# Attention value products as 64x32 TensorE tiles into two banks, and TensorE's head loop unrolled

## What was changed

Each value product is split by its 128 keys into two of 64 keys, as 64x32 tiles; keys 0 to 63 accumulate in bank 6 and keys 64 to 127 in bank 7, for every head. `copy_out` copies bank 6 and then adds bank 7. Both banks now serve every head, so the first value product of a head waits for the copy of the head before (`s_oT`). `turn_out` writes to bank 4, which `pair_scores` also uses, so the first pair of a head waits for the division of the head before (`s_out`). `pair_scores` begins in block 2, no longer in block 1, and `turn_max` moves from block 10 to 11. In the last head the projection's steps sit in blocks 2 to 9, no longer 0 to 7. TensorE's loop over six heads is written out in its code.

```diff
@@ -40,7 +40,7 @@
 SINH_TERMS = 14
 SR = (DH - 1) * H // 2
 LOADS_K, LOADS_Q = 6, 2
-G_FIRST, G_TURN = 1, 10
+G_FIRST, G_TURN = 2, 11
 X1_POOL = 2
 OUT_POOL = 7
 OUT_ROOT = 10
@@ -153,8 +153,8 @@
         s_k = [sem(f"s_k{n}") for n in range(3)]
         s_half, s_gsum, s_vhead, s_gps, s_gmax, s_shT, s_shrow, s_shift = map(
             sem, ("s_half", "s_gsum", "s_vhead", "s_gps", "s_gmax", "s_shT", "s_shrow", "s_shift"))
-        s_scores, s_exp, s_pv, s_oT, s_otr, s_rden, s_out = map(
-            sem, ("s_scores", "s_exp", "s_pv", "s_oT", "s_otr", "s_rden", "s_out"))
+        s_scores, s_exp, s_pv, s_oT0, s_oT, s_otr, s_rden, s_out = map(
+            sem, ("s_scores", "s_exp", "s_pv", "s_oT0", "s_oT", "s_otr", "s_rden", "s_out"))
 
         e_token, e_tr, e_trc, e_wo, e_woc, e_ss = map(sem, ("e_token", "e_tr", "e_trc", "e_wo", "e_woc", "e_ss"))
         e_bn0, e_clip, e_bn, e_norm, e_x1, e_bn1 = map(sem, ("e_bn0", "e_clip", "e_bn", "e_norm", "e_x1", "e_bn1"))
@@ -886,12 +886,14 @@
 
             def copy_out(g, m):
                 dve.wait_ge(s_pv, g * KB + KB)
-                nc.vector.tensor_copy(oT[:, m % 2, :], ps[:, 6 + m % 2, :]).then_inc(s_oT, 1)
+                nc.vector.tensor_copy(oT[:, m % 2, :], ps[:, 6, :]).then_inc(s_oT0, 1)
+                dve.wait_ge(s_oT0, g + 1)
+                nc.vector.tensor_tensor(oT[:, m % 2, :], oT[:, m % 2, :], ps[:, 7, :], ALU.add).then_inc(s_oT, 1)
 
             def divide(g, m):
 
                 dve.wait_ge(s_otr, g + 1)
-                tokens = ps[:, 6 + m % 2, :].rearrange("p (j c i) -> p j c i", j=CB, c=QC)
+                tokens = ps[:, 4, :].rearrange("p (j c i) -> p j c i", j=CB, c=QC)
                 nc.vector.reciprocal(rden[:, m % 2, :, :], tokens[:, :, :, DH:DH + 1].rearrange("p j c o -> p j (c o)")
                                      ).then_inc(s_rden, 1)
                 dve.wait_ge(s_rden, g + 1)
@@ -906,9 +908,8 @@
                 sum_groups(g + 1, m + 1, loaded)
                 if not first:
                     copy_out(g - 1, m - 1)
+                    divide(g - 1, m - 1)
                 for pair in range(PAIRS):
-                    if pair == 1 and not first:
-                        divide(g - 1, m - 1)
                     max_pair(g + 1, m + 1, pair)
                 set_shift(g + 1, m + 1, 4)
 
@@ -924,8 +925,8 @@
 
 
             copy_out(HEADS - 2, 0)
+            divide(HEADS - 2, 0)
             turned(0)
-            divide(HEADS - 2, 0)
             for c in range(BC):
                 if c > 0:
                     turned(c)
@@ -1177,6 +1178,8 @@
                     pe.wait_ge(s_shrow, g)
 
                 pe.wait_ge(s_gmax, (g + 1) * PAIRS + pair)
+                if pair == 0:
+                    after(pe, s_out, g - 1)
                 for half in range(2):
                     row = half * HALF
                     last = nc.tensor.matmul(ps[:, 4 + half, :],
@@ -1240,21 +1243,27 @@
                 if kb == 0:
                     pe.wait_ge(s_vhead, g + 1)
 
-                for c in range(QC):
-                    last = nc.tensor.matmul(ps[c * VW:(c + 1) * VW, 6 + m % 2, :], v_head[:, m % 2, kb, :],
-                                            probs[:, kb % 4, c * CT:(c + 1) * CT], start=(kb == 0), stop=(kb == KB - 1))
+                if kb == 0:
+                    after(pe, s_oT, g)
+                for half in range(2):
+                    keys = slice(half * HALF, (half + 1) * HALF)
+                    for c in range(QC):
+                        last = nc.tensor.matmul(ps[c * VW:(c + 1) * VW, 6 + half, :], v_head[keys, m % 2, kb, :],
+                                                probs[keys, kb % 4, c * CT:(c + 1) * CT], start=(kb == 0),
+                                                stop=(kb == KB - 1))
                 last.then_inc(s_pv, 1)
 
             def turn_out(g, m):
 
                 pe.wait_ge(s_oT, g + 1)
                 for j in range(CB):
-                    last = nc.tensor.transpose(ps[:, 6 + m % 2, j * P:(j + 1) * P],
+                    last = nc.tensor.transpose(ps[:, 4, j * P:(j + 1) * P],
                                                oT[:, m % 2, j * P:(j + 1) * P], ident_sb[:, :])
                 last.then_inc(s_otr, 1)
 
             def turn_attention(c):
                 pe.wait_ge(e_token, c + 1)
+                pe.wait_ge(s_out, HEADS - 1)
                 after(pe, e_trc, c)
                 after(pe, e_woc, 2 * min(c, BC))
                 transposes(c % 2, e_tr)
@@ -1289,22 +1298,23 @@
                         pair_scores(g + 1, m + 1, kb - G_FIRST)
                     if kb == G_TURN and not last:
                         turn_max(g + 1, m + 1, 4)
-                    if last and kb < 2 * BC:
+                    if last and 2 <= kb < 2 * BC + 2:
                         if kb % 2 == 0:
-                            turn_attention(kb // 2)
+                            turn_attention(kb // 2 - 1)
                         else:
-                            out_product(kb // 2, 4)
+                            out_product(kb // 2 - 1, 4)
 
             pe.wait_ge(s_clipped, 4 * CHUNKS)
             pe.wait_ge(s_root, CHUNKS)
             pe.wait_ge(s_vcopy, 2 * CHUNKS)
             scores(0, 0, 0, 0)
             head(0, 0, True, False, loads_of(1, LOADS_Q))
-            with pe.Fori(0, (HEADS - 2) // 6) as i:
+            for i in range((HEADS - 2) // 6):
                 for n in range(1, 7):
                     head(i * 6 + n, n, False, False, i * (2 * 16 * LOADS_Q) + loads_of(n + 1, LOADS_Q))
             head(HEADS - 1, 1, False, True, 0)
             weigh(HEADS - 1, 1, KB - 1)
+            pe.wait_ge(e_woc, 2 * BC)
             turn_out(HEADS - 1, 1)
 
             def turn_tokens(c):
```

## The program it belongs to

```python
v = _log_map(mu, x)                          # x is layer-normalised first
q = proj_h(v @ Wq.T)                         # clip, and a time-like component per head
k = proj_h(v @ Wk.T)
vv = jnp.transpose((v @ Wv.T).reshape(B, T, h, dh), (0, 2, 1, 3))
sc = (-jnp.einsum('bhqi,bhki->bhqk', q[..., :1], k[..., :1])
      + jnp.einsum('bhqc,bhkc->bhqk', q[..., 1:], k[..., 1:])) / dh ** 0.5
at = jax.nn.softmax(sc, axis=-1)             # 32 (batch, head) pairs of 2048 x 2048
out = jnp.einsum('bhqk,bhkc->bhqc', at, vv)
out = jnp.transpose(out, (0, 2, 1, 3)).reshape(B, T, d)
attn = _project(_exp_map(mu, out @ Wo.T))
x = x + _layernorm(attn)
x = x + _layernorm(ffn(_layernorm(x)))       # sigmoid gate and squared-relu products, 256 wide
```

## Baseline

| | before |
|---|---|
| median of three runs | 1389.91 us |
| the profiled execution's own time | 1392.25 us |
| its span in the profile | 1390.5 us |
| TensorE matmul busy | 1205.7 us (87%) |
| ScalarE busy | 1151.5 us (83%) |
| VectorE busy | 643.7 us (46%) |
| exponentials of the scores (L533) | 1024 of 1021 ns, 973.8 us |
| value products (L1244) | 4096 records, 552.7 us of TensorE |
| mean granted clock of TensorE | 0.968 |

### Profiler output for the unedited kernel

How to read it: one execution, slowest core, us unless ns; L and a number is a source line. 1 busy time by engine, 2 the same in 40 slices (tenths; PEclk the granted TensorE clock), 3 DMA queues, 4 the chain that set the end, 5 groups by cost and what they waited for, 6 DMA issues and landing times.

```text
span 1390.5 us, 23058 instructions
## 1 busy us (share of the span) xinstructions
PE 1205.7 (87%) x7776; PEld 371.6 (27%) x7776; DVE 643.7 (46%) x1148; ACT 1151.5 (83%) x1390; POOL 124.7 (9%) x140
## 2 busy tenths in 40 slices
PE   0897589999989999989999899999899999987795
PEld 0443222222211222212222112222122222445563
DVE  5663234433333344434333333444333333498988
ACT  3563269999998999989999989999999999557472
POOL 3232120000000000000000000000000002130113
PEclk9999899999999999999999999999999999989997
DMA  5122210000010100000000101000000000000003
GB/s 176 46 74 69 82 40 24 24 24 24 24 32 19 33 29 29 24 24 23 23 24 23 30 20 34 29 28 24 24 23 24 23 23 1 1 1 1 0 16 106
DMA packets 31186, 45.08 MB, mean 32 GB/s; under 512 B 4663, under 2 KB 22967, under 8 KB 31095
## 3 DMA queue, kind: packets, MB, share of 16 engines
q1 hardware_dynamic: 31095, 43.73, 10.6%
HBM read 31.00 MB, written 12.58 MB: 31 GB/s over the span
## 4 chain that ended last, share of the span: by engine, by line
ACT 34%; issue 29%; PE 19%; DVE 12%; ACTq 2%; SPq 2%; DMA 1%; POOL 1%; DVEq 0%; POOLq 0%
ACT work L533 31%; PE ps L1244 6%; PE ps L1233 4%; PE ps L1132 3%; PE ps L1125 3%; DVE stats L653 3%; DVE work L1018 1%; PE ps L1252 1%; DVE v_sb L979 1%; DVE y_sb L979 1%; ACTq L530 1%; DMA k_parts<-parts 1%; DVE y_sb L697 1%; PE ps L1118 1%; PE ps L1152 1%
## 5 line engine op out<-in xcount | busy, mean ns | idle before, releaser
L533 ACT ACTIVATE work<-ps 128x1024 f32<-128x1024 f32 x1024 | 973.8, 1021 | 54.2 <-PE ps L1233 44.9
L1244 PE MATMUL ps<-work,v_head 128*32 128x512 f32 x4096 | 552.7, 612 | 0.5 <-ACT work L533 0.5
L1233 PE MATMUL ps<-q_three,k_three 64*128 64x512 f16 x2048 | 400.2, 389 | 72.7 <-ACT work L533 40.9
L790 DVE TENSOR_REDUCE group_max<-ps 128x2 f32<-128x1024 f32 x248 | 303.8, 1225 | 204.1 <-PE ps L1182 204.1
L1233 PEld LDWEIGHTS ps<-q_three,k_three 64*128 64x128 f16 x2048 | 97.9, 92 | 651.1 <-ACT work L533 602.0
L889 DVE COPY square<-ps 128x512 f32<-128x512 f32 x32 | 22.1, 691 | 308.9 <-PE ps L1244 308.9
L1244 PEld LDWEIGHTS ps<-work,v_head 128*32 128x32 f32 x4096 | 80.9, 108 | 131.7 <-issue 126.9
L318 POOL TENSOR_TENSOR v_head<-v_sb,one_col 128x256 f32<-128x256 f32 x32 | 19.6, 612 | 929.2 <-PE ps L1244 929.2
L1182 PE MATMUL ps<-group_sums,q_three 48*128 48x512 f16 x496 | 95.0, 380 | 0.0
L1118 PE MATMUL ps<-ident_sb,token 128*128 128x128 f32 x192 | 29.1, 301 | 53.5 <-DVE token L751 38.1
L441 ACT ACTIVATE square<-work 120x512 f32<-120x512 f32 x32 | 20.1, 628 | 54.9 <-DVE work L759 54.8
(11 more groups left out here) (148 smaller groups left out, 834.1 us busy)
## 6 DMA issues: line engine op xcount, KB each, us to landing
k_three<-k_parts SPq DMA_DIRECT2D x64, 128.0 KB
q_three<-q_parts SPq DMA_DIRECT2D x64, 128.0 KB
x_sb<-in_x SPq DMA_DIRECT2D x8, 512.0 KB, 8.6
k_three<-k_parts SPq DMA_DIRECT2D x64, 64.0 KB
out<-y_sb SPq DMA_DIRECT2D x8, 512.0 KB, 2.9
q_parts<-parts SPq DMA_DIRECT2D x16, 240.0 KB, 2.4
k_parts<-parts SPq DMA_DIRECT2D x16, 240.0 KB, 2.4
k_three<-k_parts SPq DMA_DIRECT2D x64, 60.0 KB
```

The lines of the kernel that those rows point to most:

```text
L533: nc.scalar.activation(probs[:, kb % 4, :].rearrange("p (f a q) -> p f a q", f=2, a=2)[:, :, half, :], ps[:, half * 2:half * 2 + 2, :], AC ...
L790: nc.vector.tensor_reduce(group_max[:, m % 2, :, pair], ps[:, 4:6, :], AX_X, ALU.max).then_inc(s_gmax, 1)
L1233: last = nc.tensor.matmul(ps[:, half * 2 + n, :], kT[m % 3][rows, kb * P:(kb + 1) * P], qT[m % 3][rows, half * CT:(half + 1) * CT], start= ...
L1244: last = nc.tensor.matmul(ps[c * VW:(c + 1) * VW, 6 + m % 2, :], v_head[:, m % 2, kb, :], probs[:, kb % 4, c * CT:(c + 1) * CT], start=(kb ...
```

## Forecast, written ahead of the run

The prediction took ScalarE's back-to-back exponentials to bound the heads, with little TensorE slack. It summed 1389.9 - 17.3 (loop) + 7.5 (heads) + 4 (last head) = 1384 us, range 1370 to 1404.

## On the chip

New time over old: 1.0094, so slower.

The changed kernel takes 1403.01 us (four runs, 1402.82 to 1403.55) against 1390.14 us for the kernel before in the same comparison: a ratio of 1.0094 with a 95% interval of 1.0077 to 1.0111. It is slower by 0.9%.

A forecast was written before the change was run, and what follows sets the result against it.

The forecast's parts named there:

- The gain of the written-out loop: TensorE's loop jumps: writing the loop out removes ScalarE's idle time at four jumps, 18.4 us less four ordinary gaps, saving 17.3 us.
- The cost per head: First value product of each head waits for VectorE's copy and add: 0.25 us more per head, 7.5 us over 30 heads.
- a delay of 0.76 us: Scores behind a head's first value product come 0.76 us later; ScalarE idles about 0.65 and 0.15 us, against 0.29.
- better case: Two 64-row forms in a row change over quicker on TensorE, so product and wait start earlier; gap about 0.4 us.
- The eight small tiles should run side by side as the four do, in about 1.06 us: Value products on TensorE: eight small tiles run side by side like the four before, in about 1.06 us.
- about 0.1 us of slack: TensorE behind ScalarE's exponentials: whatever delays one score product by more than about 0.1 us is paid.
- The last head: Last head: 3.5 us from VectorE's copy to the root's table load becomes idle time; with the longer last copy 4 us.
- The named way to the other side: Twice the matmuls and weight loads make each value product 0.2 us longer, costing about 1 us per head, ending near 1407 us.

## Afterwards

### Why the direction of the prediction was wrong

**What slowed the kernel.** TensorE waits at the start of every head. The change spreads one head's output over both PSUM banks that took turns before, so the first value product of the next head can't start until VectorE has copied one bank and added the other. TensorE works in order, and the scores that ScalarE needs next stand behind that product. The profile of the changed kernel puts 24.3 us of TensorE's idle time on the add. With the add left out (half the keys missing from the output) a head went from 31.84 to 31.12 us and the kernel to 1380.9 us. With copy and add kept, 128x32 tiles in even and odd blocks' own banks, and the copy one block earlier, so that TensorE no longer waits for the add ahead of the next scores, a head took 30.77 us and the kernel 1369.2 us, against 31.59 us and 1394.9 us for the same tiles with the wait. The wait is 0.82 us per head, about 24 us over the 29 heads between two marks in the trace. Together with the smaller tiles (0.25 us per head) it cost more than the written-out loop gave.

**The gain of the written-out loop: right.** The forecast was 17.3 us from the idle time of ScalarE at four jumps. With TensorE's loop written out and nothing else the kernel took 1372.7 against 1392.5 us, and the same 29 heads 898.8 instead of 917.4 us. At each of the four jumps TensorE did nothing for 3.2 to 3.7 us, and after three of them it came back at the lower clock (0.57 on the mean of 6.1 us). The Trainium skill, "Runtime: NRT & Kernel Launch", section "Instruction fetch mechanics", says that a taken branch whose target lies outside the window already fetched has to wait for a DMA fetch of it. The trace agrees: the pauses stood at the jumps alone, the DMA's instruction queue moved 61 packets from 230 to 1150 us and 50 with the loop written out, and a head of the written-out code takes 30.99 us, as an ordinary one before.

**The cost per head: the step that failed.** For the wait of a head's first value product for copy and add, and for the smaller tiles, the forecast took 0.25 us per head, 7.5 us in all. It was 0.85 us, 24.7 us over 29 heads. Three things were wrong in it.

- It had the wait right in kind, with a delay of 0.76 us, hence gaps of 0.65 and 0.15 us against 0.29. That is 0.5 us per head, already twice the term that went into the sum. It then went half-way towards a better case without a row that spoke for it. Measured were a delay of 0.91 us and gaps of 0.82 and 0.24 us. The delay was longer because the copy starts 1.20 us after the last product's start (1.13 with 128x32 tiles) and the two hand-overs, copy to add and add to product, took 0.18 us (0.03 and 0.15) and not 0.10.
- The better case was that TensorE changes over faster between two 64-row forms. It doesn't here: scores (64x128) to value product took 0.32 us from start to start, in the changed kernel (705.18 to 705.50) as before (703.92 to 704.24), while between scores and the estimates' matmul, whose forms in the profile are 64x128 and 48x128, it took 0.22 us either way (711.54, 711.76 and 711.98 in the changed kernel). The Trainium skill, "TensorEngine Tiling (Array Packing)", section "Key Properties", says that changing the tiling mode drains TensorE; its section "Available Configurations" lists 64x32 and 64x128 apart. The trace fits that, with 0.1 us more in both kernels, but from scores to product the data type changes too (f16 to f32), and no run separates the two.
- "The eight small tiles should run side by side as the four do, in about 1.06 us" was nearly right, 1.09 us, and yet not free. With the 128x32 tiles back in the changed kernel a head took 31.59 instead of 31.84 us, 0.25 us or 7 us over 29 heads, since TensorE is just in time for the first exponential of each block. The forecast had started from ScalarE's row of 32 exponentials as one without idle time and allowed TensorE's scores about 0.1 us of slack. But exponentials whose scores are there start 0.92 us apart, 29.4 us for 32 of them, and a head took 30.99 us: the other 1.5 us ScalarE waited for scores, most of it in pieces too short to break the row. So 0.03 us was already paid.

Against these costs stands a gain that the forecast didn't price. Without the wait and with 128x32 tiles a head is 30.77 us, 0.22 us below the 30.99 us with the loop written out and the old order; the turn of the output and the first pair of estimates no longer share block 1 there. The whole 0.22 us lie between the first exponentials of blocks 2 and 3 (2.37 us with the old order, 2.15 us without), right behind these two. That fits the order, but the order wasn't run alone, so the cause of this gain isn't shown. Per head the account is -0.22 for that order and what comes with it, +0.82 for the wait and +0.25 for the tile shape, together the +0.85 us.

**The last head: near in size, not in its working.** The forecast was 4 us: 3.5 us from VectorE's last copy of the projection to the root, which it took to become idle time in full, and 0.5 us for the longer last copy of the output. From block 3 of the last head but one to the end of the span the changed kernel lost 4.7 us: 3.7 us up to the root and 1.0 us behind it. With the projection moved alone, on top of the written-out loop, the way to the root grew by only 2.4 us, although ScalarE then stood idle for 6.2 us. The last copy came 3.7 us later, and 1.3 us of that came back, because the table load no longer stood between copy and root. The other 1.3 us up to the root are what every head pays (0.85 us for the wait, 0.43 for the tile shape in the last head). The 1.0 us behind the root stays open: that stretch was 176.0 to 177.7 us over all the kernels run, and 176.5 us with copy and add but 128x32 tiles, so no run shows the 0.5 us for the longer last copy. That 4 came close to 4.7 is luck in part. Idle time ahead of the root isn't the loss itself: with the root moved two blocks later it vanished and the kernel still took 1404.7 us.

**The named way to the other side: near in size, wrong in cause.** The prediction said that products 0.2 us longer could cost 1 us per head and end near 1407 us. The products grew by 0.03 us. The forecast's sum with the measured terms gives 1389.9 - 18.6 + 24.7 + 4.7 = 1400.7 us. The 2.3 us to the measured 1403.0 us are mostly a matter of the starting point: the terms come from one profiled execution of the kernel before, which took 1392.25 us and not 1389.9. The measured time lies at the upper end of the range, on the side that was held less likely (slower, chance 0.26).

### What to carry to other kernels

- Spreading one accumulator over two PSUM banks gives up the bank in which the next result could start. Before doing it, find the first instruction that needs the bank again and what stands behind it in the same engine's order. Here that was the next scores, and a wait of 0.9 us came through to the end almost whole.
- If a result must be added from two banks, let them finish at different times. With even and odd blocks in two banks the first can be copied while the last block still computes: 1369.2 instead of 1394.9 us, with the same instructions.
- Measure parts of a mixed change apart. Here the loop alone was worth 20 us, and the rest, which cost 30 us, hid it.

### What the runs showed of the hardware that was not expected

- Three of the four jumps of TensorE's loop cost 5.3 to 5.5 us each, with a pause of 3.5 to 3.7 us: behind the pause the granted clock was at its lower level (0.57 on the mean of 6.1 us), and value products took 1.94 us instead of 1.06. The fourth, with a pause of 3.2 us and the clock at 1.00 behind it, cost 2.7 us. So somewhat less than half of the price of the first three was the clock.
- ScalarE took up exponentials of 128x1024 elements 0.92 us apart, although each lasts 1.02 us in the profile, and up to 1.07 us apart where the scores came just too late. The timeline merges them into one row, so a row that looks full can hide lateness of 0.01 to 0.15 us at an exponential. The Trainium skill, "ScalarE: Activation LUTs", section "What ACT_TABLE_LOAD costs", says that back-to-back activations overlap by about 93 ns. The trace agrees: 1.02 less 0.92 is 0.10 us.
- Eight f32 tiles of 64x32 took 1.09 us and four of 128x32 took 1.06 us for the same product, although they are 16 matmul records instead of 8.
